# x two tiles ahead, scores two groups in front, Wo spread over a pair, copied accumulators, weights by partition

**Profiler page.** One profiled execution on the slowest core, in us unless ns is written; L12 is line 12 of the kernel. 1 busy time (PEld: TensorE's weight loads), 2 busy tenths in 40 slices (PEclk: granted clock), 3 DMA queues, 4 the chain that ended last, 5 costly groups with the idle time before them and its releaser, 6 DMA issues.

```text
span 2310.4 us, 26497 instructions; the slowest of 8 cores (2286.6 to 2310.4 us)
## 1 busy us (share of the span) xinstructions
PE 1821.7 (79%) x8746; PEld 765.1 (33%) x8746; DVE 1097.2 (47%) x1580; ACT 784.3 (34%) x1107; POOL 196.2 (8%) x332
## 2 busy tenths in 40 slices
PE   3455344658677777772989798999999999999997
PEld 1111111222222222221434343444444444444443
DVE  4423233344334554442376776865355355345444
ACT  2213223336474675742313122220222222222221
POOL 2000000110010100000011112220000000000000
PEclk9677677875888998995989899999999999999999
DMA  9213322473362632139855656569001001001001
GB/s 165 68 41 97 104 73 93 138 199 122 126 148 102 167 87 92 64 77 202 188 199 189 205 177 208 179 193 312 6 23 46 24 23 46 24 23 47 24 19 37
DMA packets 102768, 251.53 MB, mean 109 GB/s; under 512 B 13926, under 2 KB 44774, under 8 KB 102124
## 3 DMA queue, kind: packets, MB, share of 16 engines
q1 hardware_dynamic: 51516, 128.19, 18.1%
q0 software_dynamic: 48240, 109.07, 18.0%
q10 hardware_dynamic: 2880, 12.58, 1.7%
HBM read 216.21 MB, written 54.54 MB: 117 GB/s over the span
## 4 chain that ended last, share of the span: by engine, by line
PE 42%; DMA 21%; DVE 17%; issue 7%; ACT 7%; SPq 3%; POOL 1%; ACTq 1%; DVEq 1%; POOLq 0%
PE p_d L581 10%; PE p_u L568 10%; PE p_g L568 9%; DMA scr_w<-c_wq 8%; ACT b_pt L961 5%; PE p_acc L468 3%; DMA a_xt<-x 3%; SPq L1103 3%; PE p_pj L360 3%; PE p_acc L452 3%; DMA a_wst<-wgt 2%; DMA a_wst<-wut 2%; PE p_st L428 2%; PE p_trd L333 2%; DMA d_wu<-scr_w 1%
## 5 line engine op out<-in xcount | busy, mean ns | idle before, releaser
L961 ACT ACTIVATE b_pt<-p_st,a_bneg 128x1024 bf16<-128x1024 f32 (+1 forms) x320 | 302.9, 983 | 187.1 <-PE p_st L428 97.6
L452 PE MATMUL p_acc<-b_pt,a_V 128*128 128x512 bf16 (+3 forms) x640 | 182.7, 369 | 88.3 <-ACT b_pt L961 79.8
L844 DVE SCALAR_TENSOR_TENSOR d_h<-p_u,g_dcu,d_sg 128x512 f32<-128x512 f32 x128 | 95.9, 749 | 326.0 <-PE p_u L568 325.5
L568 PE MATMUL p_g<-d_wg,d_xqt 128*128 128x512 fp8e4 x1024 | 243.4, 381 | 4.0 <-ACT d_xqt L1028 4.0
L568 PE MATMUL p_u<-d_wu,d_xqt 128*128 128x512 fp8e4 x1024 | 242.3, 379 | 0.3 <-DMA d_wu<-scr_w 0.3
L581 PE MATMUL p_d<-d_wd,d_hqt 128*128 128x512 fp8e4 x1024 | 231.1, 379 | 1.0 <-ACT d_hqt L1028 1.0
L539 PE MATMUL p_mlp<-c_w2b,c_h1t 128*128 128x512 bf16 x1024 | 231.3, 388 | 0.0
L518 PE MATMUL p_h<-c_xn2t,c_w1b 128*128 128x512 bf16 x1024 | 224.6, 382 | 3.3 <-ACT c_xn2t L988 3.3
L1049 ACT ACTIVATE d_sg<-p_g,g_dcg 128x512 f32<-128x512 f32 x128 | 88.0, 687 | 310.3 <-PE p_g L568 310.3
L360 PE MATMUL p_pj<-a_xnt,a_wqkv 128*128 128x512 bf16 x512 | 140.4, 439 | 13.3 <-ACT a_xnt L919 13.3
L389 PE MATMUL p_nm<-a_sq,a_ind 128*32 128x512 bf16 x64 | 22.9, 445 | 162.2 <-ACT a_sq L937 162.2
(11 more groups left out here) (131 smaller groups left out, 1901.8 us busy)
## 6 DMA issues: line engine op xcount, KB each, us to landing
a_wst<-wgt POOLq DMA_DIRECT2D x32, 512.0 KB, 4.9
a_wst<-wut POOLq DMA_DIRECT2D x32, 512.0 KB, 4.6
a_wst<-wdt POOLq DMA_DIRECT2D x32, 512.0 KB, 5.1
c_x<-scr_x SPq DMA_DIRECT2D x32, 512.0 KB, 5.5
c_wst<-wgt SPq DMA_DIRECT2D x32, 512.0 KB, 5.4
c_wst<-wut SPq DMA_DIRECT2D x32, 512.0 KB, 5.2
c_wst<-wdt SPq DMA_DIRECT2D x32, 512.0 KB, 4.9
scr_w<-c_wq POOLq DMA_DIRECT2D x96, 128.0 KB, 4.6
```

The lines of the kernel that those rows point to most:

```text
L452: mm = pe.matmul(p[:, side * 512 + lo:(side + 1) * 512], s_vb[:, v0:v0 + 128], s_pt[n % 3][:, side * 512 + lo:(side + 1) * 512], start=(kt ...
L568: mm = pe.matmul(p[n % 2][:], s_xqt[t % 2][:, k * 128:(k + 1) * 128], w8[:, k * INNER + oc * 512:k * INNER + (oc + 1) * 512], start=(k == ...
L844: v.scalar_tensor_tensor(h[:, oc * 512:(oc + 1) * 512], p_u[n % 2][:], s_dcu[:, t:t + 1], s_sg[n % 2][:], ALU.mult, ALU.mult).then_inc(d_h, 1)
L961: a.activation(s_pt[n % 3][:].rearrange("p (s q) -> p s q", s=2)[:, :, lo:512], p_st[n % 2][:].rearrange("p (s q) -> p s q", s=2)[:, :, lo ...
```

**Timings so far.**

| | us |
|---|---|
| median of 3 runs (lowest, highest) | 2311.71 (2308.41, 2409.59) |
| the profiled execution | 2312.09 |
| its span, slowest core | 2310.4 |
| busy TensorE / VectorE / ScalarE | 1821.7 / 1097.2 / 784.3 |
| chain that ended last: TensorE, DMA, VectorE, issue, ScalarE | 42%, 21%, 17%, 7%, 7% |
| load of one wm tile (512 KB), issue to landing, median | 4.6 to 5.1 |

**Task.**

```python
normed = _layer_norm(x, ln1_g, ln1_b)
q, k, v = split_heads(normed @ Wqkv + bqkv)            # 16 heads of 64
q, k = rope(q), rope(k)
attn = softmax(causal(q @ k.T / 8)) @ v
x1 = x + attn @ Wo + bo
a = x1 + gelu(_layer_norm(x1, ln2_g, ln2_b) @ W1 + b1) @ W2 + b2
x2 = _layernorm(x + a)
# bitlinear: activations to 8 bits a row, weights to {-1, 0, 1} / scale, scale = 1 / mean(|w|)
gate, up = silu(bitlinear(x2, w_gate)), bitlinear(x2, w_up)
out = _layernorm(x2 + bitlinear(gate * up, w_down))
```

**Patch.** x is loaded two tiles ahead of its use, and stage A's bias is formed a chunk at a time. TensorE issues scores two groups in front of the values, the last two diagonal blocks share one exponential, and Wo's 18 matmuls are spread over the groups from the fifth of a pair on. VectorE copies the accumulator out ahead of the reciprocal. wm tiles leave chunks 0 and 1 of stage B and are placed at pairs 16 to 30. The preparation of stage C's first four tiles goes in among stage B's last Wo matmuls. Wqkv, Wo, W1 and W2 lie in HBM by partition.

```diff
@@ inputs: each weight's rows are grouped on the host so that one partition's data is contiguous
-    wqkv_in = din("wqkv", [DM, 3 * DM])
-    w1_in = din("w1", [DM, INNER])
+    wqkv_in = din("wqkv", [128, 8 * 3 * DM])
+    w1_in = din("w1", [128, 8 * INNER])
...
+    def by_partition(w):
+        return np.ascontiguousarray(w.reshape(-1, 128, w.shape[1]).transpose(1, 0, 2).reshape(128, -1))
@@ the order of stage A (96 tiles "wm" of Wg, Wu, Wd are summed; 48 here)
+    WM_A = 48
-        if _c >= 1:
-            a_order += [("wm", next(_w)) for _ in range(1 + (_i % 3 == 0))]
+        if _c >= 1 or _i >= 6:
+            a_order += [("wm", next(_w)) for _ in range(1 + (_c >= 1 and _i in (4, 10)))]
...
+            if _p[2] == 7:
+                _bias = [("bd", _p[1]), ("bc", _p[1]), ("bias", _p[1])]
+        if _bias:
+            a_order.append(_bias.pop(0))
...
+    wm_pairs = {_p: [next(_w) for _ in range(2 if _p < 24 else 5 if _p < 28 else 4)]
+                for _p in range(16, 31)}
@@ groups of stage B: the last two diagonal blocks of a pair share one
-    b_groups = [(c, hp, kt) for c in range(4) for hp in range(8) for kt in range(4 * c + 4)]
+    b_groups = [(c, hp, kt) for c in range(4) for hp in range(8) for kt in range(4 * c + 3)]
+    def b_parts(c, kt):
+        if kt < 4 * c:
+            return [(kt, 0, 0)]
+        if kt < 4 * c + 2:
+            return [(kt, (kt - 4 * c) * 128, (kt - 4 * c) * 128)]
+        return [(kt, 256, 256), (kt + 1, 384, 128)]
@@ pe_prog, b_values: waits ahead of a pair's first block
                 if pair >= 2:
-                    pe.wait_ge(b_nrm, pair - 1)
+                    pe.wait_ge(b_rel, pair - 1)
+                    if pair < 10:
+                        pe.wait_ge(b_ln, 2 * (pair - 1))
@@ pe_prog, Wo's matmuls and the loop of stage B
-        def b_out(t, pair):
+        def b_out(t, pair, first, last):
             p = p_acc[(pair + 1) % 2]
-            pe.wait_ge(b_nrm, min(pair, 32))
+            if first == 0:
+                pe.wait_ge(b_nrm, min(pair, 32))
...
+            for step in range(first, min(last, 18)):
...
         def b_values_out(n):
             b_values(n)
             c, hp, kt = b_groups[n]
-            if c and hp < 4 and kt == 3:
-                b_out(4 * (c - 1) + hp, 8 * c + hp)
-        for n in range(len(b_groups)):
-            b_scores(n)
-            if n:
-                b_values_out(n - 1)
-        b_values_out(len(b_groups) - 1)
+            if c and hp < 4 and kt >= 4:
+                per = -(-18 // (4 * c - 1))
+                b_out(4 * (c - 1) + hp, 8 * c + hp, per * (kt - 4), per * (kt - 3))
+        b_scores(0)
+        b_scores(1)
+        for n in range(len(b_groups)):
+            if n + 2 < len(b_groups):
+                b_scores(n + 2)
+            b_values_out(n)
...
         for qs in range(4):
+            c_transpose(qs)
...
-            b_out(12 + qs, 33 + qs)
+            b_out(12 + qs, 33 + qs, 0, 18)
-        for t in range(4):
-            c_transpose(t)
@@ dve_prog
         def b_norm(pair):
-            p, r = p_acc[pair % 2], s_sum[pair % 2]
-            if c < 2:
-                v.wait_ge(b_rc, pair + 1)
-            else:
...
-                dv.inc(v.tensor_copy(r[0:64, :], p[64:128, 0:512]))
-                chained(v.tensor_copy(r[64:128, :], p[0:64, 512:1024]))
-                chained(v.reciprocal(r[:], r[:]))
...
-            dv.inc(v.tensor_mul(a[0:64, :], p[0:64, 0:512], r[0:64, :]))
-            v.tensor_mul(a[64:128, :], p[64:128, 512:1024], r[64:128, :]).then_inc(b_nrm, 1)
+            p, r, pv = p_acc[pair % 2], s_sum, s_pv
+            v.wait_ge(b_pv, b_last[pair] + 1)
+            v.wait_ge(b_nrm, pair)
+            if c:
+                dv.inc(v.tensor_copy(r[0:64, :], p[64:128, 0:512]))
+                dv.inc(v.tensor_copy(r[64:128, :], p[0:64, 512:1024]))
+            dv.inc(v.tensor_copy(pv[0:64, :], p[0:64, 0:512]))
+            v.tensor_copy(pv[64:128, :], p[64:128, 512:1024]).then_inc(b_rel, 1)
...
+            if c:
+                chained(v.reciprocal(r[:], r[:]))
+            else:
                 v.wait_ge(b_rc, pair + 1)
...
+            v.tensor_mul(s_attn[c % 2][:, hp * 512:(hp + 1) * 512], pv[:], r[:]).then_inc(b_nrm, 1)
...
         for pair in range(32):
             if pair:
                 b_norm(pair - 1)
             if pair >= 8 and pair % 8 < 4:
                 b_evac(4 * (pair // 8 - 1) + pair % 8, pair)
-            if pair < 30:
-                for j in [next(wm_next, None) for _ in range(1 + (pair % 5 < 3))]:
-                    if j is not None:
-                        wm_tile(j)
+            for j in wm_pairs.get(pair, ()):
+                wm_tile(j)
...
         b_norm(31)
+        c_prep(0)
+        c_prep(1)
...
         for qs in range(4):
             b_evac(12 + qs, 33 + qs)
+            if qs < 2:
+                c_prep(2 + qs)
@@ act_prog: reciprocals by Ln and Exp for pairs 0 to 7, not 0 to 15
-        late = {b_last[pair] + 2: pair for pair in range(16)}
+        late = {b_last[pair] + 2: pair for pair in range(8)}
@@ sp_prog
-        a_load_x(2)
-        a_load_x(3)
+        for t in range(2, 6):
+            a_load_x(t)
...
-            elif item[0] == "lnA":
-                a_load_x(item[1])
+            elif item[0] == "lnB" and item[1] + 2 < NT:
+                a_load_x(item[1] + 2)
+            if item[0] == "qk" and item[2] == 3 and item[3] == 0:
...
+                for hp in range(8):
+                    b_load_q(0, hp)
...
+        sp.wait_ge(wm_red, 96)
+        c_load_x1(0)
+        c_load_x1(1)
@@ pool_prog
         for pair in range(32):
-            if pair >= 8 and pair % 8 < 4:
-                b_rsqrt(4 * (pair // 8 - 1) + pair % 8)
-            if pair < 30:
-                for j in [next(wm_next, None) for _ in range(1 + (pair % 5 < 3))]:
-                    if j is not None:
-                        wm_load(j)
-            if pair in (13, 15, 18, 20, 22, 24):
-                w1_load((13, 15, 18, 20, 22, 24).index(pair))
+            for j in wm_pairs.get(pair, ()):
+                wm_load(j)
+            if pair in (8, 10, 12, 14, 16, 18):
+                g.wait_ge(b_rel, pair)
+                w1_load((pair - 8) // 2)
+        g.wait_ge(b_var, 12)
+        g.tensor_tensor(s_rs2[:, 0:12], s_rs2[:, 0:12], s_negh[:, 0:12], ALU.pow).then_inc(c1_rs, 1)
...
+        g.wait_ge(c_n, 4)
         for i in range(1, 4):
             w2_load(i)
```

More of the change, by code:

```diff
@@ L136, in build_program @@
     s_nmx = sb("a_nmx", [32, 4], F32, stAB)
-    s_b64 = sb("a_b64", [128, 64], F32, stAB)
+    s_b16 = sb("a_b16", [128, 16], F32, stAB)
     s_bneg = sb("a_bneg", [128, 32], F32, stAB)
     s_wac = sb("a_wac", [128, 96], F32, stAB)
+    left_at_wst = nc.sbuf_bytes_remaining
     s_wsta = [sb(f"a_wst{i}", [128, 1024], F32, stAB) for i in range(2)]
     stA = ExitStack()
+    s_xta = [sb(f"a_xt{i}", [128, DM], F32, stA) for i in range(2)]
     s_xnt = [sb(f"a_xnt{i}", [128, 8 * 512], BF16, stA) for i in range(2)]
-    s_xta = [sb(f"a_xt{i}", [128, DM], F32, stA) for i in range(2)]
+    s_nb = sb("a_nb", [32, 128], F32, stA)
     s_xn = [sb(f"a_xn{i}", [128, DM], BF16, stA) for i in range(2)]
@@ L158, in build_program @@
     s_pt = [sb(f"b_pt{i}", [128, 1024], BF16, stB) for i in range(3)]
-    s_sum = [sb(f"b_sum{i}", [128, 512], F32, stB) for i in range(2)]
+    s_sum = sb("b_sum", [128, 512], F32, stB)
+    s_pv = sb("b_pv", [128, 512], F32, stB)
     s_xt = [sb(f"b_xt{i}", [128, DM], F32, stB) for i in range(2)]
@@ L180, in build_program @@
     s_xn2t = sb("c_xn2t", [128, 8 * 512], BF16, stC)
-    s_h1t = sb("c_h1t", [128, NIC * 512], BF16, stC)
+    s_wst = [sb(f"c_wst{i}", [128, 1024], F32, stC) for i in range(3)]
+    s_wq8 = [sb(f"c_wq8{i}", [128, 1024], F8, stC) for i in range(2)]
+    sb("c_pad", [128, (nc.sbuf_bytes_remaining - left_at_wst) // 2], BF16, stC)
     s_c1x = [sb(f"c_x{i}", [128, DM], F32, stC) for i in range(2)]
     s_xn2 = [sb(f"c_xn2{i}", [128, DM], BF16, stC) for i in range(2)]
-    s_wst = [sb(f"c_wst{i}", [128, 1024], F32, stC) for i in range(3)]
-    s_wq8 = [sb(f"c_wq8{i}", [128, 1024], F8, stC) for i in range(2)]
+    s_h1t = sb("c_h1t", [128, NIC * 512], BF16, stC)
     s_x01 = [sb(f"c_x01{i}", [128, DM], F32, stC) for i in range(2)]
@@ L276, in build_program @@
         a_order += [("lnA", _t), ("lnB", _t), ("tx", _t)]
-    _pend, _w = [], iter(range(96))
+    WM_A = 48
+    _pend, _w, _bias = [], iter(range(WM_A)), []
     for _g, _job in enumerate(a_jobs):
         _c, _i = _g // 12, _g % 12
-        if len(_pend) > 1:
-            a_order.append(("sq", *_pend[0]))
+        _due = [_p for _p in _pend if _p[0] <= _g - 2]
+        _pend = [_p for _p in _pend if _p[0] > _g - 2]
+        for _p in _due:
+            a_order.append(("sq", *_p[1:]))
         a_order.append((_job[0], _g, _job[1], _job[2]))
-        if len(_pend) > 1:
-            a_order.append(("nm", *_pend.pop(0)))
+        for _p in _due:
```

(185 more changed lines are left out.)

102 lines of the change are left out of this document (44 added, 58 removed).

**Estimate beforehand.** Stage A was taken to be bound by waiting, not by an engine. Savings of 190 us in stage A, 15 in stage B and 35 before stage C sum to 240 us, giving 2070 us, range 2000 to 2145.

**Outcome.** New time over old: 0.9643, so faster.

The changed kernel takes 2225.78 to 2230.83 us; its profiled execution took 2225.78 us. Its ratio to the kernel before is 0.9643, 95% interval [0.9619, 0.9666], some 82 us. The kernel is faster, but by about a third of what was forecast (240 us).

The account below looks back on a forecast made before the run.

Parts of the forecast that it names:

- this serial chain: Stage A: VectorE waits for x, then GpSimd issues wm loads, then ScalarE idles 20 us; x early was to end this.
- such a chunk at about 75 us: Stage A: a chunk that brings in x was to fall from 142 us to near the last chunk's pace.
- 130 were put down: Stage A: two chunks that bring in x were to save 65 us each.
- a way to no gain: wm loads, not x, pace stage A, saving 40 us only; five-tile waits cost 70 us: about 2305 us.
- First chunk and start: Stage A: the first chunk and the start were to save about 50 us.
- The 10 us for the earlier bias and q loads: Stage A: loading bias and q earlier was to save about 10 us.
- 15 us net forecast: Stage B: some 35 us gained in chunks 0 to 2, less 20 us lost in chunk 3.
- 35 forecast: Stage B, chunks 0 to 2: scores further in front and fewer exponentials fill gaps, some 35 us gained.
- 20 forecast: Stage B, chunk 3: five wm tiles hold the normalisation back some 14 us, three times; 20 us lost.
- Ahead of stage C: 35 us forecast: Before stage C: preparing the first normalised tile under the last Wo matmuls was to save about 35 us.

**Why the prediction was right in place and wrong in size.**

**The main cause of the outcome is x loaded two tiles ahead, and it alone.** The kernel before with only that edit took 2209.44 us, ratio 0.9588 [0.9556, 0.9621]; the changed kernel with only that undone is no faster than the kernel before (1.0012 [0.9973, 1.0050]). Before, VectorE stood 120.5 us in twelve tiles waiting for x, and TensorE 213 us in stage A for what comes after (162.2 for the squares, 50.7 for the normalised tile); with x early alone TensorE's two waits are 109.5 us. All else in the change came to nothing on balance. Beside x early it may even cost some 13 to 16 us (2225.8 against 2209.4 us), but the intervals of the two ratios still touch.

**The direction and the place were right.** The forecast was 2070 us with most of the gain in stage A, because x, GpSimd's loads of the weight tiles and ScalarE's sums formed a chain. Measured are 2226 us, with 96 us gained up to the first scores and 10 lost behind them.

**The step that failed: "With x in place early this serial chain falls apart, and I put such a chunk at about 75 us".** It did not fall apart; it lost one link. The power of a tile's variance still stood ahead of the wm loads in GpSimd's program, so loads, wm sums, squares, the next projection, rope and the next statistics still followed each other, every 26 us a tile. A chunk with x takes 104 us, not 75, so two chunks brought 77 us where 130 were put down. The 75 us were borrowed from the last chunk, which not only loads no x: it has no statistics and no power either, so nothing there holds the wm loads back. With the loads issued two tiles earlier in GpSimd's program, and no work taken away, a chunk took 70 to 74 us and the first scores started 74 us earlier. The 75 us were the pace with that link cut too, which the change did not do. The forecast had named a way to no gain: the wm loads, not x, set the pace, and stage A saves 40 us only. That was half right: x set the pace first (95 us), and the wm loads set what was left (83 us).

**First chunk and start: 50 us forecast, 8 measured** (chunk 1 begins at 142 us instead of 150). With x early alone in the kernel before it begins at 111 us, so the term itself was worth 39; the change gave 31 of these back in two places. The forecast had no term for the weights' layout: by partition, the weight loads pushed the third tile of x from 22 to 39 us and the first projection from 35 to 51; with the weights by rows again the first projection was at 34.6 us, chunk 1 began at 124 us, and the kernel was 14 to 19 us faster than with the whole change. And the change puts wm tiles into the first chunk, behind the same power: with their loads two tiles ahead chunk 1 began at 127 us. The two were not undone together. The 10 us for the earlier bias and q loads came out in size: the last chunk with the hand-over to stage B takes 66 us instead of 77 (79 with x early alone).

The Trainium skill, page "DMA: Bandwidth & Descriptors", section "Queues, rings and completion order", says that a DMA engine switches between queues only after a whole packet of one of them. The runs agree in direction only: a 512 KB load on another queue landed 17 us later beside the longer contiguous runs; none shows the switching itself, or how much a packet of that kind held.

**Stage B: 15 us net forecast, minus 2 measured.** Here the mechanism was right, and the size of one term was off. Chunks 0 to 2 gained 30 us (35 forecast). In chunk 3 the five wm tiles hold the normalisation back by 14 us, as forecast, three times; TensorE waited 19.4 to 20.5 us each time, and the chunk lost 33 us (20 forecast). With the 48 tiles of stage B left out, TensorE's wait for the normalisation fell from 108.4 to 57.2 us and stage B from 503 to 443 us. The scores in front did cut TensorE's wait for exponentials, from 79.8 to 22.5 us, but the wm tiles that the change crowded into fewer pairs, and Wo's matmuls that start only when the normalisation is done, took it back. What the kernel before would gain without its own 48 tiles there was not measured.

**Ahead of stage C: 35 us forecast, none measured.** From the last values to stage D it took 590 us instead of 582. The first tiles of stage C are prepared early, and the first MLP matmul starts 55 us after the last values instead of 74; then TensorE waits 22.8 us for the GELU, which waits for stage B's last store, 25 us under way beside the loads of W1 and W2. Holding those loads back until the stores had landed took that wait away (2.2 us) and still brought nothing (589 us): TensorE then stood 38.2 instead of 17.2 us for the next chunk's first prepared tile. What fails in the term is that the idle time ahead of a stage was taken for gain without asking what is next in line: VectorE's ternary tiles and their loads.

**What to carry to other kernels.**

When a wait goes, write down the loop that is left, engine by engine in program order, and time it before giving the stage the pace of a neighbour: an instruction that waits for a late result holds every DMA issue behind it on the same engine, and here moving the issue ahead of it (83 us) was worth nearly as much as loading x early (95 us). Spare work that fills one engine's gaps (sums of weight tiles) is not free where it stands between two steps of a loop that another engine waits for; the runs left it out there, and no better place for it was tried. A gain in front of a stage counts only after the wait that comes next there is known.

**What the hardware showed unexpectedly.**

The weight loads by partition move the same 109.07 MB through the software queue in 27632 packets instead of 48240 and take the same share of the DMA engines (18.0% in both pages); but a 512 KB load of x on another queue took 25 us from its issue instead of 8. A layout with far fewer packets can be the slower one for what shares the engines with it.

The mean granted clock of TensorE (a share of 2.4 GHz, between its levels of 1.2 and 2.4) was higher where waits had gone: in the windows from the first projection to the first scores it is 0.76 before and 0.83 after, and 0.87 to 0.90 in the chunks with the wm loads ahead, while TensorE's busy time in that stage stays at 240 us in the first two (239.7 and 239.5):

```profile
35.00:514.10 479.10, 239.72 (x968) 92.57 (x969) 162.50 (x266) 134.59 (x240) 34.47 (x63) 0.76 0.39 101
```

```profile
51.20:417.70 366.50, 239.46 (x968) 90.79 (x968) 163.16 (x275) 132.80 (x240) 33.21 (x61) 0.83 0.45 122
```
